# Rows of 809 edges loaded in transfers of 80 and 9 rows, packed over seven iterations instead of four

## What was changed

The 89 rows of 809 edges are loaded by two transfers, of 80 and of 9 rows, for each of `dst`, `edge_type` and `src`. The counts that are waited for grow from 80 to 96. `LONG_B` is packed with one step at each of the places 1 to 3, so over seven iterations (8 to 14), and its words follow in iterations 15 and 16 instead of 12 and 13. `LONG_A` keeps its pace. POOL waits for the third word at group 84 and for the fourth at group 85, where it waited for both at group 84. The sources of the long rows are converted by ScalarE after their types. The order checks of the long rows move with `STATICS` by three iterations, and the fetch of single rows begins three blocks later.

```diff
+LONG_CUTS = (0, LONG_B.rows // 16 * 16, LONG_B.rows - 1)
+EDGE_LOADS = 3 + len(LONG_CUTS)
...
-FETCH_FROM = 11
+FETCH_FROM = 14
...
-WORDS_IN = [None, 7, 12, 13]
-LOOPS_IN = [None, 7, 13]
+PART_OF_GROUP = {LONG_A.first_group: 2, LONG_B.first_group: 3, LONG_B.first_group + 1: 4}
+WORDS_IN = [None, 7, 15, 16]
+LOOPS_IN = [None, 7, 16]
 LONG_FROM = [3, 8]
-STATICS = 17
+LONG_PACE = [(0, 1, 2, 2, 0), (0, 1, 1, 1, 0)]
+STATICS = 20
...
-                w, rows = LONG_B.width + more, LONG_B.rows - 1
-                sp.dma_start(long_i[1][0:rows, a, 0:w], rows_of(v, LONG_B.first_edge, rows, w, LONG_B.width)).then_inc(done, 16)
-                sp.dma_start(long_i[1][rows:rows + 1, a, 0:LAST_ROW],
+                w = LONG_B.width + more
+                for p, e in zip(LONG_CUTS[:-1], LONG_CUTS[1:]):
+                    sp.dma_start(long_i[1][p:e, a, 0:w],
+                                 rows_of(v, LONG_B.first_edge + p * LONG_B.width, e - p, w, LONG_B.width)).then_inc(done, 16)
+                sp.dma_start(long_i[1][LONG_B.rows - 1:, a, 0:LAST_ROW],
...
-                    if g in PART_GROUPS[1:]:
-                        pool.wait_ge(src_ready, PART_WORDS[PART_GROUPS.index(g)])
+                    if g in PART_OF_GROUP:
+                        pool.wait_ge(src_ready, PART_OF_GROUP[g])
...
+                if part:
+                    act.wait_ge(edges_in[0], 16 * EDGE_LOADS)
+                    nc.scalar.activation(to[:, 0, 0:w], of[:, 0, 0:w], ACT.Copy).then_inc(src_conv, 1)
...
                     dve.wait_ge(type_conv, k + 2)
+                    dve.wait_ge(src_conv, k + 2)
...
-                    counted(nc.vector.tensor_copy(srcs, word_i))
...
-                    at = 5 * (i - since) + (0, 0, 1, 3, 5)[q]
-                    if since <= i and 1 <= q <= 3:
-                        for step in long_steps(k)[at:at + (0, 1, 2, 2, 0)[q]]:
+                    at = sum(LONG_PACE[k]) * (i - since) + sum(LONG_PACE[k][0:q])
+                    if since <= i:
+                        for step in long_steps(k)[at:at + LONG_PACE[k][q]]:
```

More of the change, by code:

```diff
@@ L680, in _ @@
                 if k == NORM_STEPS - 1:
-                    act.wait_ge(edges_in[2], 80)
+                    act.wait_ge(edges_in[2], 16 * EDGE_LOADS)
                     typed_offsets(0)
@@ L1172, in _ @@
                 if k == 3:
-                    dve.wait_ge(edges_in[1], 80)
+                    dve.wait_ge(edges_in[1], 16 * EDGE_LOADS)
                     for to, of in zip([first, *long], [first_i, *long_i]):
@@ L1182, in _ @@
             scales(NORM_STEPS - 1)
-            dve.wait_ge(edges_in[0], 80)
+            dve.wait_ge(edges_in[0], 16 * EDGE_LOADS)
             nc.vector.tensor_scalar(first[:, 0, 0:RAW], first_i[:, 0, 0:RAW], -HOLE, None, ALU.add).then_inc(src_conv, 1)
```

## The program it belongs to

```python
h = jnp.maximum(_layernorm(x, axis=-1), 0.0)
# of (h, W, W_root, bias, edge_index, edge_type):
x_j = h[src]
out = h @ W_root + bias
for r in range(8):
    m = (edge_type == r).astype(h.dtype)
    msg = x_j @ W[r] * m[:, None]
    agg = jax.ops.segment_sum(msg, dst, num_segments=n)
    cnt = jax.ops.segment_sum(m, dst, num_segments=n)
    out = out + agg / jnp.maximum(cnt, 1.0)[:, None]
return x + out
```

## The kernel as it stood

| | us |
|---|---|
| median of 3 runs | 1045.15 (1043.31 to 1045.2) |
| the profiled execution | 1044.91 |
| its span, first to last instruction | 1042.9 |
| POOL busy | 754.9 (72%) |
| PE busy | 764.3 (73%) |
| DVE busy | 720.7 (69%) |
| ACT busy | 410.9 (39%) |

### One profiled run, no edit

One profiled execution on the slowest core, in us unless ns is written; L12 is line 12 of the kernel. 1 busy time (PEld: TensorE's weight loads), 2 busy tenths in 40 slices (PEclk: granted clock), 3 DMA queues, 4 the chain that ended last, 5 costly groups with the idle time before them and its releaser, 6 DMA issues.

```text
span 1042.9 us, 17316 instructions
## 1 busy us (share of the span) xinstructions
PE 764.3 (73%) x4301; PEld 628.1 (60%) x4301; DVE 720.7 (69%) x2370; ACT 410.9 (39%) x811; POOL 754.9 (72%) x799
## 2 busy tenths in 40 slices
PE   0057787767878978788787787777878777787787
PEld 0037676656756756566566575665656666565676
DVE  2478898999688665765756657566575765746776
ACT  3587343432443424325234243342432425233242
POOL 7247777777777777777777777777777777777772
PEclk9998767576676766766767667676676867667679
DMA  4559222221222222222222222222222222222221
GB/s 123 188 157 219 74 56 56 53 53 51 58 56 59 56 57 57 57 59 58 56 58 56 59 57 56 60 54 59 58 56 59 57 57 58 57 58 57 57 57 28
DMA packets 52030, 70.97 MB, mean 68 GB/s; under 512 B 15346, under 2 KB 37037, under 8 KB 51931
## 3 DMA queue, kind: packets, MB, share of 16 engines
q0 software_dynamic: 25152, 51.56, 19.0%
q1 hardware_dynamic: 26779, 18.30, 6.7%
HBM read 63.40 MB, written 6.40 MB: 67 GB/s over the span
## 4 chain that ended last, share of the span: by engine, by line
POOL 53%; issue 19%; PE 9%; DVE 8%; DMA 5%; SPq 4%; ACT 2%; DVEq 0%; POOLq 0%
POOL hg L612 53%; PE acc L1809 3%; PE fin L1840 2%; DMA hg<-h_table,src_i 2%; DMA long_rows<-in_src 2%; DVE ring L1264 1%; SPq L459 1%; DVE onehot L1250 1%; SPq L468 1%; SPq L502 1%; DVE x_all L1348 1%; PE zp L1829 1%; ACT hg L717 1%; DMA x_all<-in_x 1%; DVE fin L1299 1%
## 5 line engine op out<-in xcount | busy, mean ns | idle before, releaser
L612 POOL DMA_INDIRECT hg<-h_table,src_i x762 | 729.8, 958 | 261.9 <-issue 228.3
L1809 PE MATMUL acc<-onehot,hg 128*128 128x96 f32 (+4 forms) x1584 | 410.0, 373 | 204.9 <-DMA hg<-h_table,src_i 154.3
L1809 PEld LDWEIGHTS acc<-onehot,hg 128*128 128x128 f32 x1584 | 321.6, 252 | 285.8 <-issue 220.9
L1264 DVE TENSOR_TENSOR ring<-ring,acc 128x512 f32 x264 | 179.9, 682 | 220.2 <-PE acc L1816 212.1
L742 ACT ACTIVATE hT<-zp 128x116 f32<-128x116 f32 x50 | 13.4, 267 | 526.1 <-PE zp L1847 524.6
L1250 DVE TENSOR_SCALAR onehot<-iota,key_f 128x96 f32<-128x96 f32 (+4 forms) x792 | 195.8, 292 | 10.1 <-issue 1.2
L1813 PE MATMUL acc<-onehot,ones_bf 128*128 128x96 bf16 (+4 forms) x792 | 202.4, 256 | 0.0
L1840 PE MATMUL fin<-w_sb,blk 128*116 128x128 f32 x800 | 170.6, 383 | 0.0
L1840 PEld LDWEIGHTS fin<-w_sb,blk 128*116 128x116 f32 x800 | 152.9, 275 | 12.0 <-issue 11.9
L1348 DVE SCALAR_TENSOR_TENSOR x_all<-fin,inv,x_all 116x128 f32<-116x128 f32 x400 | 138.9, 347 | 14.5 <-DVE x_all L1338 0.8
L732 ACT ACTIVATE loop_far<-iota,loop_key 96x256 f32<-96x256 f32 x264 | 132.4, 502 | 33.3 <-PE acc L1816 19.3
(11 more groups left out here) (191 smaller groups left out, 393.2 us busy)
## 6 DMA issues: line engine op xcount, KB each, us to landing
hg<-h_table SPq DMA_DIRECT2D x768, 0.5 KB
hg<-h_table,src_i POOLq DMA_INDIRECT x762, 2.5
out<-x_all SPq DMA_DIRECT2D x53, 58.0 KB
x_all<-in_x SPq DMA_DIRECT2D x7, 384.0 KB, 15.4
h_table<-h_all SPq DMA_DIRECT2D x7, 384.0 KB
h_all<-h_table SPq DMA_DIRECT2D x5, 504.0 KB
x_all<-in_x SPq DMA_DIRECT2D x5, 504.0 KB
w_sb<-in_L_gnn_W SPq DMA_DIRECT2D x1, 512.0 KB
```

The lines of the kernel that those rows point to most:

```text
L612: nc.gpsimd.indirect_dma_start(out=hg[:, slot_of(t), :], out_offset=None, in_=x if g < XG else table, in_offset=bass.IndirectOffsetOnAxis( ...
L1264: nc.vector.tensor_tensor(ring[:, :, :, at], ring[:, :, :, at], acc[:, slot_of_group(g), :, :].rearrange("p a (r n) -> p a r n", r=R), ALU ...
L1809: nc.tensor.matmul(both[:, 0, :, a:e], hg[:, slot, :], hot.rearrange("p (r n) -> p r n", r=R), start=(j == 0), stop=(j == GT - 1), skip_gr ...
```

## On the chip

Run time went down by 2.6%.

The changed kernel takes 1017.51 us (median of 4 runs, 1016.64 to 1020.16) against 1045.18 us (1043.31 to 1045.25) of the kernel before on the same chip: ratio 0.9744, interval 0.9721 to 0.9766, faster by 27.7 us. The forecast was 1016.2 in a range of 1014.0 to 1022.5. The profiled execution is the slowest of the four, 1020.16 us with a span of 1018.2 us; the same kernel measured again beside later experiments took 1017.04 (1014.89 to 1018.14), profiled at 1015.48.

The account below looks back on a forecast made before the run. POOL's gathers, held until 63.45 us by the late table, were taken as the bound. Start -29.0, buffer waits +0.3 and casts -0.2 gave -28.9 us from 1044.91, plus 0.24 to the median: 1016.2 us, range 1014.0 to 1022.5.

Parts of the forecast that it names:

- What bounds the kernel: POOL's row gathers from 63.45 us on; its 29.9 us wait for the table's stores delays the start and the end.
- Part 1, the transfers: Loads up to the table: 80 rows run like 128-row pieces, POOL starts at 34.5, 29.0 us earlier (27.5 to 29.65).
- the stores' share behind the long rows: Table stores before POOL's start: their share queues on the one loaded engine, holding POOL 6.2 us past their issue at 57.24.
- Does the rest keep up?: POOL's buffer waits at groups 11 and 12: room of 0.2 and 0.1 us left, a wait of 0.3 us put in.
- The rival of exhausted buffers: Sums behind the sources: their chain moves less than POOL, the ten groups of buffers run out, 1021 us; chance 0.15.
- Part 2, the conversion: Source casts moved from VectorE to ScalarE: 1.5 us on ScalarE's path to group 2, 0.2 us gained from the casts.
- the 0.7 us apiece: Gathers beside VectorE's two casts: upper bound of the gain for each cast removed, 1.3 us in all.
- Part 3, the packing: VectorE's packing over seven iterations in place of four: POOL's gather excess stays, so nothing (-1 to +1.5 us).
- Part 4, the words: POOL's waits for words at groups 84 and 85, and the later fetch: room about 8.6 us, so nothing.
- Sum: Whole kernel: start -29.0, buffer waits +0.3, casts -0.2, together -28.9 us, for a median of 1016.2 us.

Follow-up runs that it names:

- experiments 3 and 4: Changed kernel with the 89 rows cut into 79 and 10 (experiment 3): 1042.31 us, ratio 0.9986; into 88 and 1 (experiment 4): 1018.16 us, ratio 0.9756.

## Review

### Why the prediction was right

**What bounds the kernel**: right. POOL's start moved by 63.45 - 35.92 = 27.5 us in the profiled execution, and the end with it.

**Part 1, the transfers.** 80 rows at the rate of 128-row pieces: right, by the share of 1.05 and by experiments 3 and 4. The chain behind it was sized term by term, and measured so in the profiled execution:

| term | forecast | measured |
|---|---|---|
| third piece of `x` in | 9.5 (9 to 11) | 11.1 |
| to ScalarE's second piece | 2.2 | 2.2 |
| to its fourth | 5.0 | 5.0 |
| to the last result | 14.0 | 14.0 |
| issue of the last stores | 1.24 | 1.29 |
| landing, to POOL's start | 2.5 and 0.1 | 2.3 |
| POOL's start | 34.5 (33.8 to 36.0) | 35.9 |

The one term that was off is the landing of the third piece, by 1.6 us, just past its range. It varies: 9.55, 9.72, 9.85, 10.04 and 10.32 us in the load split alone (both profiles), the casts on VectorE, the second profile of the changed kernel and the split with the conversion, with POOL's start at 33.65, 34.76, 34.60, 34.42 and 34.42; but 10.91 and 35.72 in the kernel with a third fetched group, whose loads are those of the changed kernel. So five of seven executions with these loads started within 0.9 us of the forecast 34.5, and the profiled one was late. The landing is not the only term that varies: 9.55 and 9.72 led to starts 1.1 us apart, since from ScalarE's last result to POOL's start it took 2.9 us in the one and 3.8 in the other. At 28.74 VectorE took the source rows without a wait, so they were in by then (forecast 23 to 28). On the other side the prediction explained the kernel before only halfway: it named the stores' share behind the long rows, but had no size for it. The 8.0 us is worked out above.

**Does the rest keep up?** Right: the longest wait for a sum was 0.3 us in the profiled execution and 0.6 in the second profile. The details came out otherwise and cancelled. The first sums moved by 71.10 - 47.04 = 24.1 us in place of 25.3, as ScalarE's type conversion came at 30.82 in place of 29.2; POOL moved by 27.7 there in place of 29.0. Group 11 was left 0.3 us of room (0.2 forecast), group 12 0.8 (0.1). In the execution in which POOL started earliest (the load split alone, 33.65), its waits for sums, in the page's form of the earlier trace rows, were 26 with 0.8 us at most, of which each has 0.3 that POOL needs anyhow. The rival of exhausted buffers was that close.

```profile
POOL hg L616 <- PE acc L1820: 8.6, 26, 0.8
```

**Part 2, the conversion.** The copies took 0.53 and 0.87 us, 1.4 for the pair (1.5 forecast). The gain of 0.2 us from the casts was not there (ratios 0.9746 without them and 0.9745 with). The step that failed is the reading of the earlier trace rows: the 1.60 us was put down to the cast beside the gather, but the gather had begun inside the TENSOR_TENSOR of 90x809 ahead of the cast and ended 0.82 us after it, and that instruction stays. So the row gave no price for a cast at all, and the 0.7 us apiece was never to be had there. The prediction had drawn on the Trainium skill ("SBUF — State Buffer", section "SBUF: two separate sides") for copies. No run here shows a gather held up by a cast; the same section names also VectorE instructions with two inputs in SBUF, against GpSimd instructions that read SBUF, and the trace agrees with that for the TENSOR_TENSOR (1.60 to 1.76 us where 0.94 is usual). The step is small, a term of 0.2 us inside the spread.

**Part 3, the packing.** Nothing (-1 to +1.5) was forecast; thin packing alone measured +0.6 us (-0.3 to +1.5, from the ratio's interval). Right as far as it can be told; parts 2 to 4 together, forecast at about nothing, probably cost 1 to 2 us.

**Part 4, the words.** Right: no wait at group 84 or 85.

**Sum.** In the profiled execution -27.5 at the start, +1.7 in the gathers (962.5 against 960.8 us from gather 25 to the last) and +1.2 behind the last gather (19.8 against 18.6): -24.6, against -28.9. That execution is the slowest of the changed kernel; the medians differ by 27.7. In the second profile it is -29.0, -0.5 and +0.2: -29.3. So the forecast of the median was off by 1.3 us. Parts 2 to 4 are one likely share of that, but not all of it can be put down to them: the load split alone gained 27.9 and 28.1 us by its medians, against the 29.0 forecast for the start, and the changed kernel measured again gained 26.5. The sum is right by its main term, and its last us is within what executions differ by.

### What to carry to other kernels

When SyncE spends several us on the issue of a small transfer, or the DMA share falls to 0.06 while loads are outstanding, one engine is holding a whole transfer: give its slowest dimension a number of rows that is a multiple of 16, and load the rest apart. Price such a transfer twice, by its own bytes at one engine's rate and by that engine's sixteenth of all that is issued behind it, stores included. Once all engines are full, putting some loads first makes others late; look at which of them the chain behind needs last. Before a lengthened instruction is put down to the one beside it, look in which instruction it began and how long after that one's end it ended.

### What the runs showed of the hardware that was not expected

One engine's backlog delays whatever has a share on it, even stores that had long been issued: 9.7 us between the last store's issue and the complete table with the rows of `src` in one transfer, 2.0 us (33.66 to 35.6) in the changed kernel. It also holds the issuing queue: 11.10 us for the issue of the single row behind the 89 rows of `edge_type`, and 11.85 us for the 79 and 10 rows themselves; 0.25 us for the single row when 80 and 9 go ahead of it.

A gather that POOL begins inside a TENSOR_TENSOR of 90x809 ends 0.82 us after that instruction, and so takes up to 1.76 us where 0.94 is usual; a cast of 90x809 that ran beside a gather from start to end added nothing (1.02 us, all of it explained by the TENSOR_TENSOR ahead).

The same kernel's landing of one early load varied by 1.1 us between two executions (11.11 and 10.04), and POOL's start by 1.5 us (35.92 and 34.42). The spans differed by 4.7 us, so most of the spread arose later. A forecast of such a chain to under 1 us is not to be had from one profile.
